# Node slot numbers kept in spare columns of the first node tensor, and PSUM banks awaited in halves

## The chip, the core and the metric

The kernel runs on one core of one Trainium2 chip. The metric is the device time of one execution in microseconds (us). Below, PE is TensorE (matmuls and transposes), DVE is VectorE, ACT is ScalarE, POOL is GpSimd (here elementwise adds, and DMAs that gather or scatter rows by an index), SP is SyncE, which issues the plain DMAs. "128x1024" is 128 partitions of 1024 float32 each.

## What is computed

A stack of four graph layers with residuals and layer norms, over 50,000 nodes and 25,000 edges of width 256, in float32:

```python
x = _layernorm(x + _L0_gnn_ref(x, edge_index, edge_weight, ...))      # weighted GCN, then a two-layer MLP
x = _layernorm(x + _L1_gnn_ref(x, edge_attr_64, src, dst, ...))       # edge attention, 8 heads
x = _layernorm(x + _L2_gnn_ref(x, edge_index, ...))                   # two self-loop attention layers, 4 heads
x = _layernorm(x + _L3_gnn_ref(x, edge_index, edge_weight, ...))      # two GCN blocks, then a projection
```

Each layer ends in a segment sum over the edges' destinations. Only nodes that some edge points to need those sums; for the others a layer is a plain per-node function.

## The kernel before

Nodes are padded to 50,176 = 128 x 392 and edges to 25,088 = 128 x 196. The program sorts the edges by destination and by source, and then runs in stages, each a block in which every engine has its own queue of instructions and semaphores tie them together:

- `sort` (0 to 162 us) and `marks` (to 189 us) sort the keys and derive index tables: `gather_idx` (the source node of each edge), `own_idx` (its destination node), `scatter_idx` (the destination node at the last edge of each destination, out of range elsewhere). `marks` also fills `node_tab_d`, a table in DRAM of two words per node, with each node's own number.
- `first_pass` (1,044 to about 2,740 us) takes all nodes through layers 0 to 2 as if no edge pointed to them after layer 0. It works in 98 groups of 4 tiles of 128 nodes. Three matmuls share the four banks of `ps_h` in turn: product z (lines 1619 and 1621), product a (1632) and product b (1644); between them stand the transposes of z, a and b (1586, 1597, 1608). The queue of PE in one turn of the loop is z, turn z, turn a, a, turn b, b, each for another group. ACT empties the banks of a and b tile by tile (1705, 1714); DVE empties all four banks of z in one instruction (`residual`, 1745), in its queue behind the factors of the three layer norms (1464, 1465, 1727, 1728) and `third_sum` (1764, with the statistics 1447 and 1451). POOL in each turn issues four gathers of `sums` rows (1560), then four DMAs of `place_slots` (line 640 in the first 49 groups, which scatter slot numbers `NP + e` into `node_tab_d`; line 648 in the next 49, which gather edge fields), then adds a bias to `x2` (1570, 128x1024). The node tensor `x1` is stored in rows of 256 floats (1530).
- `project_edges` ("proj", 2,765 to 3,325 us) gathers for each group of 7 edge tiles 7 rows blocks of `x1` by `gather_idx` (1309) and 7 by `own_idx` (1316), multiplies them, and stores the own rows to `x1_own` (1405).
- attention and `sum_edges`, then `slot_pass("gat_in")` (3,782 to 4,203 us), 49 groups of 4 edge tiles: load `x1_own` and `sums` (2095), add (2233), layer norm (`apply`, 1472), transpose (2129), matmul (2141), empty (2191), and store both `x2` (`x_in`) and `h2a` (2104). The queue of PE in a turn is product, then turn; that of ACT is root, flatten (2163), apply, take (2191). The tile of `x2` has two buffers, so `apply` of group g waits until `x2` of group g-2 is stored. POOL adds a bias to `x2` in place after it was transposed, which SP's store waits for, and ahead of each such add it issues four gathers of `find_slots` (677): these read `node_tab_d` at `gather_idx` and give `loc`, the row in which each edge's source stands in the later tables (its slot number if it has one, else its node number).
- `loc` is used from the stage after that on (lines 1170, 1038). The remaining stages are not touched.

The order of the work is written out by hand: `in_slots` and `straight` run a list of (step, lag) pairs for each engine. In `first_pass` the waits in question are:

```python
upto(pe, b_taken, k, GN * (g - 6), GN * NG)      # product z, 1617: all four banks emptied of product b
upto(pe, r1_done, k, g + 5, NG)                  # product a, 1627: residual has emptied all four banks
```

Of the kernel before, what the change touches and what calls it, by code (L numbers as in the profile page):

```python
# [15 lines left out]
P = 128  # L16
# [84 lines left out]
def build(nc, a, out):  # L101
    with ExitStack() as whole:
# [9 lines left out]
        node_tab_d = dram("node_tab_d", (NP, 2), I32)  # L112
# [3 lines left out]
        x1, x3 = dram("x1", (NP, D)), dram("x3", (NP, D))  # L116
# [267 lines left out]
        def sort():  # L384
            with phase("sort") as ph:
# [7 lines left out]
                aux = ph.sb("aux", [P, NT, AUX])  # L393
# [28 lines left out]
                def _(pool):  # L422
# [6 lines left out]
                    nc.gpsimd.memset(aux[:, :, 2:AUX], 0.0).then_inc(aux_set, 1)  # L429

# [34 lines left out]
                @block.scalar  # L465
                def _(act):
                    act.wait_ge(aux_set, 3)
                    act.dma_start(xw.rearrange("(p t) c -> p t c", p=P)[:, :, D:RW], aux[:, :, :]).then_inc(aux_stored, 16)
                    act.wait_ge(aux_stored, 16)
# [42 lines left out]
        def marks():  # L512
            with phase("marks") as ph:
# [9 lines left out]
                fill = ph.sb("fill", [P, NT, 2], I32)  # L523
# [7 lines left out]
                def _(pool):  # L531
                    nc.gpsimd.iota(fill[:, :, 0], [[1, NT]], base=0, channel_multiplier=NT).then_inc(filled, 1)
                    nc.gpsimd.memset(fill[:, :, 1], 0).then_inc(filled, 1)
# [6 lines left out]
                def _(sp):  # L540
# [3 lines left out]
                    sp.wait_ge(filled, 3)  # L544
# [3 lines left out]
                    sp.wait_ge(written, 48)  # L548
# [73 lines left out]
        def place_slots(ph, t, fields):  # L622

            row = ph.sb("slot_row", [P, ET, 2], I32)
# [6 lines left out]
            def begin(pool):  # L631
                nc.gpsimd.iota(row[:, :, 0], [[1, ET]], base=NP, channel_multiplier=ET).then_inc(numbered, 1)
                nc.gpsimd.memset(row[:, :, 1], 0).then_inc(numbered, 1)
# [30 lines left out]


        def find_slots(ph, t):

            loc2 = ph.sb("loc2", [P, ET, 2], I32)
            moved = ph.sem("loc_moved")
            landed = [ph.gather_sem(f"loc_landed{b}") for b in range(7)]  # L670
            batch = 4

            def step(pool, n):
                if n >= 7:
                    pool.wait_ge(landed[n % 7], 16 * batch * (n // 7))
                for c in range(n * batch, (n + 1) * batch):
                    nc.gpsimd.indirect_dma_start(
                        out=loc2[:, c, :], out_offset=None, in_=node_tab_d[:, :],
                        in_offset=bass.IndirectOffsetOnAxis(ap=t["gather_idx"][:, c:c + 1], axis=0)).then_inc(landed[n % 7], 16)

            def end(pool):
                for b in range(7):
                    pool.wait_ge(landed[b], 16 * ET // 7)
                nc.gpsimd.tensor_copy(t["loc"][:, :], loc2[:, :, 0]).then_inc(moved, 1)
                pool.wait_ge(moved, 1)

            return step, end
# [589 lines left out]
        def project_edges(eh, et):  # L1277
# [3 lines left out]
            with phase("proj") as ph:  # L1281
                rows, own = ph.sb("rows", [P, 2, GE, D]), ph.sb("own", [P, 2, GE, D])
# [3 lines left out]
                rows_free = ph.sem("rows_free")  # L1286
# [73 lines left out]
                def _(dve):  # L1360
# [1022 lines left out]
```

## Time and profile before

| | us |
|---|---|
| median of 3 runs | 8050.63 (8042.82 to 8053.69) |
| profiled execution | 8046.19 |
| its span | 8044.4 |
| first pass, first gather to the last work | 1,044 to about 2,740 |
| gat_in | 3,782 to 4,203 |

The profiled execution is one run of the program with the hardware profiler on; its own time lies 1.8 us above its span and 4.4 us under the median. Busy shares over the span are PE 72%, DVE 63%, ACT 51%, POOL 48%; no engine is full over the whole, since the stages have different limits. So the stages are read one at a time.

### The profile page before, as it was taken

The page shows a single profiled execution, that of the slowest core. Times are in us where ns is not written, and L with a number is a line of the kernel's source. Part 1 is how long each engine was busy: PE and PEld are TensorE (multiplying, and loading weights), DVE is VectorE, ACT ScalarE, POOL GpSimd, SP SyncE. Part 2 cuts the span into 40 slices and gives each one's busy share as a digit, 9 for nine tenths or more (in the row PEclk, how much of TensorE's full clock was granted, in tenths as well). Part 3 has the DMA queues.
Part 4 walks back from the last instruction along what each step waited for, and adds up shares of the span by engine and source line. Part 5 has one row for each costly group of instructions (what it writes and reads, how often), then busy time and mean ns, then how long its engine had stood idle before and what let it go on. Part 6 is the DMA issues. An engine that isn't in the chain of part 4 may idle for free. (4 is left out here: it accounts for less than half of the span.)

```text
span 8044.4 us, 104388 instructions
## 1 busy us (share of the span) xinstructions
PE 5777.1 (72%) x26988; PEld 4303.3 (53%) x26988; DVE 5052.0 (63%) x13127; ACT 4097.6 (51%) x8982; POOL 3830.5 (48%) x3414
## 2 busy tenths in 40 slices
PE   0794069889999799577669968899685880483087
PEld 0784047666766577455556645777454550252054
DVE  6100357877777511487547788657787973574398
ACT  0353347777777522144556635556443883354233
POOL 0757767666666276212877501036311227203677
PEclk9997579999999888688889978999887895687588
DMA  4674666666666455375768756787566875796586
GB/s 53 194 241 155 208 182 225 220 220 220 215 222 227 146 193 193 125 237 196 258 234 261 231 178 222 277 277 257 170 232 218 318 261 195 259 328 210 204 315 243
DMA packets 751452, 1774.26 MB, mean 221 GB/s; under 512 B 159564, under 2 KB 345170, under 8 KB 750766
## 3 DMA queue, kind: packets, MB, share of 16 engines
q1 hardware_dynamic: 574366, 1505.15, 53.3%
q0 software_dynamic: 126016, 255.86, 11.9%
q10 hardware_dynamic: 50768, 9.83, 1.0%
q8 instruction: 115, 1.88, 0.1%
q14 instruction: 187, 1.53, 0.1%
HBM read 894.27 MB, written 884.01 MB: 221 GB/s over the span
## 5 line engine op out<-in xcount | busy, mean ns | idle before, releaser
L1885 POOL TENSOR_TENSOR nodes_x<-nodes_x,bp_all 128x512 f32<-128x512 f32 x196 | 248.8, 1271 | 1368.6 <-DVE nodes_x L1985 1207.1
L1560 POOL DMA_INDIRECT first_got<-sums,first_xw_in x392 | 402.8, 1028 | 437.5 <-PE first_ps_t L1586 325.5
L1123 DVE SCALAR_TENSOR_TENSOR sum_run<-sum_run,not_first_d,sum_rows 128x256 f32<-128x256 f32 x588 | 286.1, 487 | 336.3 <-ACT sum_rows L1093 318.2
L1632 PE MATMUL first_ps_h<-wa,first_at 128*128 128x264 f32 x1568 | 391.2, 405 | 102.1 <-DVE first_x_in L1745 85.0
L1621 PE MATMUL first_ps_h<-w,first_zt 128*128 128x256 f32 x1568 | 453.8, 413 | 0.0
L1893 PE MATMUL gat_f_node_h<-w,nodes_t 128*128 128x256 f32 x1536 | 442.0, 411 | 0.0
L1038 POOL DMA_INDIRECT sum_rows<-h3b,loc x196 | 191.1, 975 | 489.6 <-POOLq L177 430.2
L1632 PEld LDWEIGHTS first_ps_h<-wa,first_at 128*128 128x128 f32 x1568 | 303.7, 199 | 169.3 <-issue 66.1
L1146 PE MATMUL sum_carry<-sum_run,carry_mat_d 128*128 128x256 f32 x6 | 3.0, 603 | 535.3 <-DVEq L1126 535.3
L1893 PE MATMUL gat_s_node_h<-w,nodes_t 128*128 128x256 f32 x1080 | 371.8, 476 | 0.0
L1644 PE MATMUL first_ps_h<-wb,first_bt 128*128 128x264 f32 x1568 | 367.0, 388 | 6.3 <-ACT first_h2a_out L1705 5.0
L742 PE MATMUL project_ps_h<-ww,project_vt 128*128 128x256 f32 x1568 | 356.0, 380 | 0.2 <-ACT project_vt L755 0.2
L1472 ACT ACTIVATE nodes_o<-nodes_x,nodes_ln_o_nm,nodes_ln_o_rs 128x256 f32<-128x256 f32 x392 | 213.6, 596 | 273.8 <-DVE nodes_ln_o_nm L1465 273.8
L1170 POOL DMA_INDIRECT gat_f_rows<-h2b,loc x196 | 210.9, 1076 | 293.4 <-POOLq L177 237.5
L1093 ACT ACTIVATE sum_rows<-sum_rows,weight_d 128x256 f32<-128x256 f32 x392 | 162.3, 494 | 364.5 <-DMA sum_rows<-h3a,loc 183.8
L1644 PEld LDWEIGHTS first_ps_h<-wb,first_bt 128*128 128x128 f32 x1568 | 291.5, 191 | 52.2 <-issue 7.3
L2141 PE MATMUL gat_in_ps_h<-wa,gat_in_vt 128*128 128x264 f32 x784 | 229.8, 457 | 124.3 <-ACT gat_in_out_h_out L2191 124.0
L1371 DVE COPY proj_rows_t<-proj_ps_t 128x256 f32<-128x256 f32 x196 | 82.2, 424 | 369.8 <-PE proj_ps_t L1333 196.4
L742 PEld LDWEIGHTS project_ps_h<-ww,project_vt 128*128 128x128 f32 x1568 | 291.7, 191 | 36.2 <-ACT project_vt L755 0.5
L1458 ACT ACTIVATE nodes_ln_o_sd<-nodes_ln_o_mv,eps 128x2 f32<-128x2 f32 x196 | 57.9, 295 | 495.8 <-DVE nodes_ln_o_mv L1451 495.8
L1621 PEld LDWEIGHTS first_ps_h<-w,first_zt 128*128 128x128 f32 x1568 | 271.3, 193 | 69.9 <-issue 2.5
L1893 PEld LDWEIGHTS gat_f_node_h<-w,nodes_t 128*128 128x128 f32 x1536 | 264.6, 192 | 68.0 <-issue 2.0
(476 smaller groups left out, 18208.8 us busy)
## 6 DMA issues: line engine op xcount, KB each, us to landing
sums<-sum_run SPq DMA_DIRECT2D x112, 896.0 KB, 4.2
x<-first_x_out SPq DMA_DIRECT2D x196, 512.0 KB, 6.6
first_xw_in<-xw SPq DMA_DIRECT2D x98, 528.0 KB, 4.7
h2a<-first_h2a_out SPq DMA_DIRECT2D x98, 528.0 KB, 7.5
h2b<-first_h2b_out SPq DMA_DIRECT2D x98, 528.0 KB, 5.6
project_x<-in_x SPq DMA_DIRECT2D x98, 512.0 KB
xw<-project_rows SPq DMA_DIRECT2D x98, 512.0 KB, 3.2
first_x_in<-in_x SPq DMA_DIRECT2D x98, 512.0 KB, 5.8
```

The costliest lines, as they stand in the source:

```text
L742: last = nc.tensor.matmul(ps_h[:, half, j * D:(j + 1) * D], vt[:, s, c, tile * P:(tile + 1) * P], ww1[:, c, :], start=c == 0, stop=c == 1)
L1038: nc.gpsimd.indirect_dma_start(out=rows[:, u, j, :], out_offset=None, in_=source, in_offset=bass.IndirectOffsetOnAxis(ap=index[:, c:c + 1] ...
L1123: st.then(nc.vector.scalar_tensor_tensor(run[:, s, j, :], prev, t["not_first"][:, g * GE + j:g * GE + j + 1], rows[:, u, j, 0:D], ALU.mult ...
L1170: nc.gpsimd.indirect_dma_start(out=rows[:, u, j, :], out_offset=None, in_=table, in_offset=bass.IndirectOffsetOnAxis(ap=t["loc"][:, c:c + ...
L1472: last = nc.scalar.activation(self.dst[:, b % self.dst_depth, j, :], self.src[:, b % self.src_depth, j, :], ACT.Identity, bias=self.nm[:, ...
L1560: nc.gpsimd.indirect_dma_start(out=got[:, b, j, :], out_offset=None, in_=sums[:, :], in_offset=bass.IndirectOffsetOnAxis(ap=xw_in[:, b, j, ...
L1621: last = nc.tensor.matmul(ps_h[:, j, 0:D], zt[:, s, c, j * P:(j + 1) * P], w2[:, c, :], start=False, stop=c == 1)
L1632: last = nc.tensor.matmul(ps_h[:, j, 0:RW], at[:, s, c, j * P:(j + 1) * P], wa[:, c, :], start=c == 0, stop=c == 1)
L1644: last = nc.tensor.matmul(ps_h[:, j, 0:RW], bt[:, s, c, j * P:(j + 1) * P], wb[:, c, :], start=c == 0, stop=c == 1)
L1885: nc.gpsimd.tensor_tensor(x, x, bp_all[:, None, :].broadcast_to([P, self.M, D]), ALU.add).then_inc(self.x3_biased, 1)
L1893: last = nc.tensor.matmul(buf[:, j * D:(j + 1) * D], v[:, c, j * P:(j + 1) * P], w[:, c, :], start=bias is None and c == 0, stop=c == 1)
L2141: last = nc.tensor.matmul(ps_h[:, j, 0:width], vt[:, s, c, j * P:(j + 1) * P], weight[:, c, 0:width], start=bias is None and c == 0, stop= ...
```

## The change

Four things are changed together.

1. The table `node_tab_d` goes. `x1` gets rows of 264 floats (`RW`); column 256 holds the node's slot number, as integer bits. In `sort` POOL fills `aux1` with node numbers and zeros (two instructions) and ACT's queue stores it to the spare columns of `x1`. The scatters of `place_slots` write there. `first_pass` stores `x1` into columns 0 to 255.
2. `project_edges` gathers whole rows of 264 floats, and DVE copies column 256 of the 7 tiles of a group to `loc` (128x7) ahead of its other work; POOL waits for that copy (`placed`) two groups later. The store to `x1_own` takes columns 0 to 255.
3. `find_slots` goes, with its 196 gathers in gat_in; POOL's queue there is the adds alone.
4. In `first_pass` product z waits for each bank by itself, `z_made` and `r1_done` count halves, `residual` is two instructions of 128x512, and product a waits for the first half before its first tile and for the second before its third.

```diff
@@ sort @@
+                    nc.gpsimd.iota(aux1[:, :, 0].bitcast(I32), [[1, NT]], base=0, channel_multiplier=NT).then_inc(aux_set, 1)
+                    nc.gpsimd.memset(aux1[:, :, 1:AUX], 0.0).then_inc(aux_set, 1)
...
-                    act.wait_ge(aux_stored, 16)
+                    act.wait_ge(aux_set, 5)
+                    act.dma_start(x1.rearrange("(p t) c -> p t c", p=P)[:, :, D:RW], aux1[:, :, :]).then_inc(aux_stored, 16)
+                    act.wait_ge(aux_stored, 32)
@@ marks @@
-                    nc.gpsimd.iota(fill[:, :, 0], [[1, NT]], base=0, channel_multiplier=NT).then_inc(filled, 1)
-                    nc.gpsimd.memset(fill[:, :, 1], 0).then_inc(filled, 1)
...
-                    sp.dma_start(node_tab_d.rearrange("(p t) c -> p t c", p=P), fill[:, :, :]).then_inc(written, 16)
@@ place_slots @@
-                        out=node_tab_d[:, :], out_offset=bass.IndirectOffsetOnAxis(ap=t["scatter_idx"][:, c:c + 1], axis=0),
-                        in_=row[:, c, :], in_offset=None, bounds_check=NP - 1, oob_is_err=False).then_inc(written[n % 7], 16)
+                        out=x1[:, :], out_offset=bass.IndirectOffsetOnAxis(ap=t["scatter_idx"][:, c:c + 1], axis=0),
+                        in_=row[:, c, :], in_offset=None, element_offset=D, bounds_check=NP - 1, oob_is_err=False).then_inc(written[n % 7], 16)
@@ project_edges @@
-                rows, own = ph.sb("rows", [P, 2, GE, D]), ph.sb("own", [P, 2, GE, D])
+                rows, own = ph.sb("rows", [P, 2, GE, RW]), ph.sb("own", [P, 2, GE, RW])
...
+                        if g >= 2:
+                            pool.wait_ge(placed, g - 1)
...
+                            dve.wait_ge(landed[s], 16 * GE * (k + 1))
+                            nc.vector.tensor_copy(t["loc"][:, bass.ds((2 * k + s) * GE, GE)], rows[:, s, :, D].bitcast(I32)).then_inc(placed, 1)
...
-                        sp.dma_start(by_edge(x1_own)[:, bass.ds((2 * k + s) * GE, GE), :], own[:, s, :, :]).then_inc(own_stored[s], 16)
+                        sp.dma_start(by_edge(x1_own)[:, bass.ds((2 * k + s) * GE, GE), :], own[:, s, :, 0:D]).then_inc(own_stored[s], 16)
@@ first_pass: store x1, products z and a, residual @@
-                        sp.dma_start(over_nodes(x1)[:, bass.ds(g * GN, GN), :], x1_out[:, b, :, :]).then_inc(x1_stored[b], 16)
+                        sp.dma_start(over_nodes(x1)[:, bass.ds(g * GN, GN), 0:D], x1_out[:, b, :, :]).then_inc(x1_stored[b], 16)
...
-                        upto(pe, b_taken, k, GN * (g - 6), GN * NG)
                         for j in range(GN):
+                            upto(pe, b_taken, k, GN * (g - 7) + j + 1, GN * NG)
...
-                        last.then_inc(z_made, 1)
+                            if j % 2 == 1:
+                                last.then_inc(z_made, 1)
...
-                        upto(pe, r1_done, k, g + 5, NG)
...
                         for j in range(GN):
+                            if j % 2 == 0:
+                                upto(pe, r1_done, k, 2 * (g + 4) + j // 2 + 1, 2 * NG)
...
-                        dve.wait_ge(z_made, g + 1)
-                        nc.vector.tensor_tensor(x_in[:, b, :, :], ps_h[:, :, 0:D], x_in[:, b, :, :], ALU.add).then_inc(r1_done, 1)
-                        dve.wait_ge(r1_done, g + 1)
+                        for h in range(2):
+                            dve.wait_ge(z_made, 2 * g + h + 1)
+                            nc.vector.tensor_tensor(x_in[:, b, 2 * h:2 * h + 2, :], ps_h[:, 2 * h:2 * h + 2, 0:D], x_in[:, b, 2 * h:2 * h + 2, :],
+                                                    ALU.add).then_inc(r1_done, 1)
+                        dve.wait_ge(r1_done, 2 * (g + 1))
@@ gat_in @@
-                        straight(SG, [(lambda k, u: find_step(pool, U * k + u), 0), (add_bias, 0)], U)
-                        find_end(pool)
+                        in_slots(pool, SG, [(add_bias, 0)], U)
```

On PE, in the loop of `first_pass`, these instructions stand from the end of product b to product a before (names: `first_b_taken` is counted up by ACT as it empties each bank of product b, `first_r1_done` by `residual`):

```order
L1644 MATMUL first_ps_h<-wb,first_bt 128x264
L1423 ISA [waits first_z_flat]
L1619 MATMUL first_ps_h<-bias_b,ones 128x256 [waits first_b_taken]
L1621 MATMUL first_ps_h<-w,first_zt 128x256 x2
L1619 MATMUL first_ps_h<-bias_b,ones 128x256
...
L1597 MATMUL first_ps_t<-ident,first_x 128x128 x7
L1632 MATMUL first_ps_h<-wa,first_at 128x264 [waits first_r1_done,first_a_flat]
L1632 MATMUL first_ps_h<-wa,first_at 128x264 x7
```

The same place on PE with the change (its line numbers are other ones):

```order
L1402 ISA [waits first_z_flat]
L1598 MATMUL first_ps_h<-bias_b,ones 128x256 [waits first_b_taken]
L1600 MATMUL first_ps_h<-w,first_zt 128x256 x2
L1402 REGISTER_ALU
...
L1576 MATMUL first_ps_t<-ident,first_x 128x128 x7
L1402 ISA [waits first_a_flat]
L1613 MATMUL first_ps_h<-wa,first_at 128x264 [waits first_r1_done]
L1613 MATMUL first_ps_h<-wa,first_at 128x264 x3
L1402 REGISTER_ALU
L1613 MATMUL first_ps_h<-wa,first_at 128x264 [waits first_r1_done]
L1613 MATMUL first_ps_h<-wa,first_at 128x264 x3
```

No matmul has moved; the first wait is for one bank in place of four, three more waits with a register step each stand inside product z, and product a is cut in two by a second wait.

On POOL, at the start of gat_in, stand before:

```order
L1053 DMA sums<-sum_lead_out,lead_idx_d 25344x256
L998 UNCONDITIONAL_BRANCH
L2057 UNCONDITIONAL_BRANCH
L677 DMA gat_in_loc<-node_tab_d,gather_idx_d 128x2 x4
L2066 TENSOR_TENSOR gat_in_out_x<-gat_in_out_x,gat_all 128x1024
```

The same place on POOL with the change:

```order
L1028 DMA sums<-sum_lead_out,lead_idx_d 25344x256
L973 UNCONDITIONAL_BRANCH
L2038 UNCONDITIONAL_BRANCH
L2047 TENSOR_TENSOR gat_in_out_x<-gat_in_out_x,gat_all 128x1024 x4
L76 UNCONDITIONAL_BRANCH
L76 ISA
L2047 TENSOR_TENSOR gat_in_out_x<-gat_in_out_x,gat_all 128x1024
```

The groups of four gathers ahead of each add are gone, and the adds now stand in a loop.

## Rows read from the trace of the kernel before

**Rows 1.** Stage windows; columns: length, PE, PEld, DVE, ACT, POOL, PEclk, DMA share, GB/s.

```profile
50.00:60.00 10.00, 1.66 (x7) 1.26 (x8) 7.77 (x19) 0.00 (x0) 0.00 (x0) 1.00 0.02 1
3780.00:4203.00 423.00, 274.78 (x1176) 220.94 (x1176) 225.47 (x594) 215.72 (x490) 343.27 (x247) 0.86 0.69 246
```

**Rows 2.** Window of the first pass, only instructions on `first_x_in`: length, DVE, ACT.

```profile
1400.00:2600.00 1200.00, 184.99 (x355) 146.39 (x283) 0.99 0.67 219
```

**Rows 3.** Waits in the first pass (1040 to 2700): us in total, times, longest.

```profile
POOL first_got L1560 <- PE first_ps_t L1586: 325.5, 77, 6.8
...
PE first_ps_h L1632 <- DVE first_x_in L1745: 85.0, 61, 2.3
...
PE first_ps_h L1619 <- ACT first_h2b_out L1714: 44.5, 91, 0.6
```

**Rows 4.** Timeline of the first pass, two turns: start, length, instruction, wait before it.

```profile
1506.24 3.80 PE L1632 MATMUL first_ps_h<-wa,first_at 128*128 128x264 f32 x16 [0.59 <-DVE first_x_in L1745]
...
1514.96 0.28 PE L1619 MATMUL first_ps_h<-bias_b,ones 3*128 3x256 bf16 x1 [0.48 <-ACT first_h2b_out L1714]
...
1515.33 2.92 DVE L1465 SCALAR_TENSOR_TENSOR first_ln_nm<-first_ln_mv,first_ln_rs 128x4 f32<-128x4 f32 x1
...
1515.85 2.38 POOL L1570 TENSOR_TENSOR first_x<-first_x,gat_all 128x1024 f32<-128x1024 f32 x1
...
1519.95 1.04 PE L1586 MATMUL first_ps_t<-ident,first_got 128*128 128x128 f32 x8
...
1522.55 1.19 DVE L1745 TENSOR_TENSOR first_x_in<-first_ps_h,first_x_in 128x1024 f32<-128x1024 f32 x1
...
1523.89 3.80 PE L1632 MATMUL first_ps_h<-wa,first_at 128*128 128x264 f32 x16 [2.03 <-DVE first_x_in L1745]
...
1532.11 2.37 POOL L1570 TENSOR_TENSOR first_x<-first_x,gat_all 128x1024 f32<-128x1024 f32 x1
...
1540.13 3.80 PE L1632 MATMUL first_ps_h<-wa,first_at 128*128 128x264 f32 x16 [0.63 <-DVE first_x_in L1745]
```

**Rows 5.** Timeline near the end of the first pass, where POOL's gathers are over.

```profile
2661.68 3.73 PE L1632 MATMUL first_ps_h<-wa,first_at 128*128 128x264 f32 x16
...
2676.99 3.80 PE L1632 MATMUL first_ps_h<-wa,first_at 128*128 128x264 f32 x16 [0.56 <-issue]
```

**Rows 6.** One line, its instructions: count, min/median/max ns (128x512 from PSUM).

```profile
L1998 DVE TENSOR_TENSOR nodes_x<-gat_f_node_h,nodes_x x96: 678/683/690, 4216.6 to 5747.2; 128x512 f32<-128x512 f32 x96
```

**Rows 7.** Groups by line in gat_in: busy us, mean ns; idle before.

```profile
L2141 PE MATMUL gat_in_ps_h<-wa,gat_in_vt 128*128 128x264 f32 x784 | 229.8, 457 | 124.3 <-ACT gat_in_out_h_out L2191 124.0 <-ACT gat_in_vt L2163 0.3
L677 POOL DMA_INDIRECT gat_in_loc<-node_tab_d,gather_idx_d x196 | 225.7, 1151 | 56.1 <-issue 52.3 <-POOLq L177 3.7
...
L2066 POOL TENSOR_TENSOR gat_in_out_x<-gat_in_out_x,gat_all 128x1024 f32<-128x1024 f32 x49 | 116.3, 2373 | 8.8 <-PE gat_in_ps_t L2129 8.0
```

**Rows 8.** Timeline of gat_in, one turn.

```profile
3907.79 0.36 SPq L2104 DMA_DIRECT2D x_in<-gat_in_out_x  x1
...
3910.46 2.07 ACT L1472 ACTIVATE gat_in_out_x<-gat_in_r,gat_in_ln_nm,gat_in_ln_rs 128x256 f32<-128x256 f32 x4 [3.23 <-DMA x_in<-gat_in_out_x]
...
3912.89 3.83 PE L2141 MATMUL gat_in_ps_h<-wa,gat_in_vt 128*128 128x264 f32 x16 [1.76 <-ACT gat_in_out_h_out L2191]
...
3916.56 1.04 PE L2129 MATMUL gat_in_ps_t<-ident,gat_in_out_x 128*128 128x128 f32 x8
```

**Rows 9.** DMA issues: count, KB each, median us from issue to landing.

```profile
xw<-project_rows SPq DMA_DIRECT2D x98, 512.0 KB, 3.2
...
h2b<-gat_mid_out_h_out SPq DMA_DIRECT2D x49, 528.0 KB, 5.2
...
proj_own<-x,own_idx_d POOLq DMA_INDIRECT x196, 2.7
...
gat_f_rows<-h2a,loc POOLq DMA_INDIRECT x196, 3.8
```

**Rows 10.** Waits in proj (2765 to 3325): us in total, times, longest.

```profile
PE proj_ps_t L1333 <- DMA proj_own<-x,own_idx_d: 40.8, 10, 25.2
```

More of the change, by code:

```diff
@@ L111, in build @@
         edge_pair = dram("edge_pair", (EP, 4), I32)
-        node_tab_d = dram("node_tab_d", (NP, 2), I32)
         sums = dram("sums", (SUM_ROWS, D))
@@ L115, in build @@
         xw = dram("xw", (NP, RW))
-        x1, x3 = dram("x1", (NP, D)), dram("x3", (NP, D))
+        x1, x3 = dram("x1", (NP, RW)), dram("x3", (NP, D))
         x1_own, x2_in, x3_in, x4_in = (dram(n, (EP, D)) for n in ("x1_own", "x2_in", "x3_in", "x4_in"))
@@ L392, in sort @@
                 pair_loaded, paired, pair_stored = ph.sem("pair_loaded"), ph.sem("paired"), ph.sem("pair_stored")
-                aux = ph.sb("aux", [P, NT, AUX])
+                aux, aux1 = ph.sb("aux", [P, NT, AUX]), ph.sb("aux1", [P, NT, AUX])
                 aux_set, aux_stored = ph.sem("aux_set"), ph.sem("aux_stored")
@@ L522, in marks @@
                 first_key = ph.sb("first_key", [P, P])
-                fill = ph.sb("fill", [P, NT, 2], I32)
                 zeros = ph.sb("zeros", [P, D])
@@ L543, in _ @@
                             sp.dma_start(raw[:, n, o, :], sorted_words[o, off:off + EP].rearrange("(p t) -> p t", p=P)).then_inc(loaded, 16)
-                    sp.wait_ge(filled, 3)
-                    sp.dma_start(node_tab_d.rearrange("(p t) c -> p t c", p=P), fill[:, :, :]).then_inc(written, 16)
+                    sp.wait_ge(filled, 1)
                     for r in range(0, 2 * P, P):
                         sp.dma_start(sums[EP + r:EP + r + P, :], zeros[:, :]).then_inc(written, 16)
-                    sp.wait_ge(written, 48)
+                    sp.wait_ge(written, 32)
                 @block.tensor
@@ L622, in place_slots @@
         def place_slots(ph, t, fields):
-            row = ph.sb("slot_row", [P, ET, 2], I32)
+            row = ph.sb("slot_row", [P, ET, 2])
             numbered = ph.sem("slot_numbered")
@@ L631, in begin @@
             def begin(pool):
-                nc.gpsimd.iota(row[:, :, 0], [[1, ET]], base=NP, channel_multiplier=ET).then_inc(numbered, 1)
-                nc.gpsimd.memset(row[:, :, 1], 0).then_inc(numbered, 1)
+                nc.gpsimd.iota(row[:, :, 0].bitcast(I32), [[1, ET]], base=NP, channel_multiplier=ET).then_inc(numbered, 1)
+                nc.gpsimd.memset(row[:, :, 1], 0.0).then_inc(numbered, 1)
                 pool.wait_ge(numbered, 2)
@@ L663, in place_slots @@
             return begin, step, end
[L666 to L687, printed above, removed]
         def projection(ph, ps_t, ps_h, made):
@@ L1285, in project_edges @@
                 ps_t, ps_o, ps_f, ps_e = (ph.ps(n, [P, 2, 512]) for n in ("ps_t", "ps_o", "ps_f", "ps_e"))
-                rows_free = ph.sem("rows_free")
+                rows_free, placed = ph.sem("rows_free"), ph.sem("placed")
                 landed = [ph.gather_sem("landed0"), ph.gather_sem("landed1")]
@@ L1614, in product_z @@
                         if isinstance(k, int):
-                            upto(pe, r1_done, k, g, NG)
+                            upto(pe, r1_done, k, 2 * g, 2 * NG)
                             upto(pe, a_taken, k, GN * (g - 4), GN * NG)
-                        upto(pe, b_taken, k, GN * (g - 6), GN * NG)
                         for j in range(GN):
+                            upto(pe, b_taken, k, GN * (g - 7) + j + 1, GN * NG)
                             nc.tensor.matmul(ps_h[:, j, 0:D], ones3[:, :], bias3["b2"][:, 0:D], start=True, stop=False)
@@ L1638, in product_b @@
                         if isinstance(k, int):
-                            upto(pe, r1_done, k, g + 7, NG)
+                            upto(pe, r1_done, k, 2 * (g + 7), 2 * NG)
                             upto(pe, b_taken, k, GN * g, GN * NG)
@@ L1676, in flat_z @@
                         if later(k, g):
-                            act.wait_ge(z_made, g - 1)
+                            act.wait_ge(z_made, 2 * (g - 1))
                         for c in range(2):
@@ L2041, in slot_pass @@
                 turn_lag, flat_lag, product_lag = lag + 1, lag + 2, lag + 3
-                if kind == "gat_in":
-                    find_step, find_end = find_slots(ph, t)
                 block = ph.block()
```

## The prediction, made before the changed kernel had run

> **What bounds the kernel now.** I read the windows by stage first, since no engine is full over the whole span, then the waits of the two stages that the change touches most, and then their timelines, one turn of the loop at a time.
>
> In the first pass the window from 1400 to 2600 holds 355 instructions on `first_x_in`: one residual and four statistics per group, so 71 groups in 1200 us, 16.90 us each, with the DMA engines 67% busy [rows 2]. The timeline shows what sets that period. Product a starts at 1506.24, 1523.89 and 1540.13: turns of 17.65 and 16.24 us, 33.89 for the pair [rows 4]. PE stood idle before product a each time (2.03 and 0.63 us) until the residual on DVE was done. The residual was late because DVE was: its 128x4 instruction of the norm factors (L1465) lasted 2.92 us and ended at 1518.25, where POOL's bias add (L1570) ended at 1518.23. So DVE is held as long as POOL adds. POOL's add in turn stands behind eight DMA issues that start when PE has turned z, and POOL waited for that 77 times [rows 3]. That closes a chain over two turns, which the rows give piece by piece [rows 4]:
> - product a to the end of turn z: 1506.24 to 1519.95 + 1.04 = 1520.99, that is 14.75 us;
> - from there to the end of POOL's add: 1532.11 + 2.37 = 1534.48, 13.49 us;
> - from there to the next product a but one: 1540.13, 5.65 us (after the other add: 1518.23 to 1523.89, 5.66).
>
> The sum is 33.89, exactly the two turns. Where POOL has no DMAs left, product a follows product a after 15.31 us [rows 5]: that is PE's own limit.
>
> In gat_in POOL is the bound: its gathers take 225.7 us and 56.1 of gaps, its adds 116.3, together 398.1 us or 8.12 per group of 49, in a stage where PE is busy 275 of 423 us [rows 1, 7]. Everything else waits for the add and the store behind it.
>
> **The first pass, part by part.** (a) Product z now waits for one bank. Before, PE waited 0.48 us for the last bank in 91 of 98 groups [rows 3, 4]; the four banks are emptied in order and product z needs 5 us for its four tiles, so the later banks are free in time. Worth 0.48 us in the first piece of the chain. (b) Product a waits for half of the residual. The whole one takes 1.19 us [rows 4], a 128x512 add from PSUM 0.68 [rows 6], so the first half is done 0.51 us earlier, and the second, due 0.7 us later, is covered by the first two tiles of product a (half of 3.80 us). Worth 0.51 us in the last piece. The second instruction costs DVE 2 x 0.68 - 1.19 = 0.17 us per turn; it lies behind the point where PE is released, and DVE waits afterwards for the next norm's root, so I take nothing. (c) Three more waits with a register step each stand in product z and one in product a. Product b has had a wait and a register step in front of each tile all along. I take nothing; the worst that they can do is to eat the 0.48 again. So the pair of turns takes 33.89 - 0.48 - 0.51 = 32.90 us, 16.45 per group, 0.49 less. In the groups outside the window, which run nearer to PE's limit, (a) alone gives about the same. 98 x 0.5 = **49 us**. Both ends: nothing at all, or, if DVE were no longer held, PE's limit of 15.31 - 0.48 = 14.83 us per group. For the range I keep 15 to 95.
>
> (d) The store of `x1` goes out in pieces of 1 KB rather than 4 KB. The store of `xw` has the same pieces and the same row pitch and lands in 3.2 us [rows 9]; the buffer is wanted again only two turns later. Nothing, with DMA at 67%. (e) The scatters of slot numbers keep their size and count (8 bytes per row, same index), so POOL's time stays. That their targets lie 1,056 bytes apart matters only to the landing, and POOL waits for that seven batches later.
>
> **The gat_in stage.** With the gathers gone POOL holds 2.37 us of a group, and another chain is next: `x2` has two buffers, so group g is applied when the store of g-2 has landed. Its pieces [rows 8]: store issued 3907.79 to apply 3910.46, 2.67 us; to product 3912.89, 2.43; to the end of the transposes 3916.56 + 1.04, 4.71; add 2.37 [rows 7]; two handovers, some 0.26. That is 12.44 us for two groups, 6.22 each. But products took 229.8 / 49 = 4.69 us on average [rows 7] and not the 3.83 of this turn, as the granted clock was 0.86 [rows 1]. With that the pair takes 13.3 us, 6.65 per group. Saved: (8.12 - 6.65) x 49 = **72 us**. Bounds: 6.22 per group gives 93 us. From the other side, the stores may land later once the stage moves the same 2.1 MB per group faster; in the next such pass a store of this size landed after 5.2 us [rows 9]. That adds (5.2 - 2.67) / 2 = 1.27, 7.9 per group, and leaves 11 us. Of the two I am nearer to the unchanged landing, since at 6.65 us per group the rate is some 315 GB/s against 246 now, and the queue drains before each store.
>
> **The proj stage.** DVE's copy of 128x7 comes when the rows have landed and before PE's transposes are ready; POOL's wait for it is met a group earlier. Nothing. The gathered rows grow from 1,024 to 1,056 bytes. Rows of that size landed in 3.8 us in a busier stage, against 2.7 here [rows 9]. PE waited for the own rows ten times, once at the start [rows 10]; 1.1 us more on every second group of 28 would be 15 us, on the nine that wait 10. I take **6 us lost**, range 0 to 15. No gain is possible here, as nothing is removed.
>
> **The start.** The second store of spare columns queues behind the first on the same queue. The first is through by 50 us: the DMA share is then 0.02 [rows 1]. The second, as long, ends before 100 us, and the sort stage lasts to 162, so it is covered by DVE's sorting. Without that cover it would cost its 45 us. The fill of the old table was covered by DVE in `marks`. Nothing either way, at most some us if it delays the first loads of keys.
>
> **Sum.** -49 - 72 + 6 = -115 us. Against the profiled execution's 8046.2 that is 7931; the median lies 4.4 above, so **7936 us**.
>
> **The rivals.**
> - *Later landings.* gat_in stays near 7.9 per group, bound by its own stores: 11 us saved there, total -54, 7997 us; with landings between, 7965. For it: the stage would then be the next to be DMA-fed. Against: a queue that drains. 17%.
> - *The first pass gives nothing.* The two waits fall away, but the chain's middle piece takes the gain back, because POOL's add then meets DVE at a later instruction or the added steps on PE cost what they save: -72 + 6, 7985 us. For it: turns of 17.65 and 16.24 alternate, so the point where the two engines meet is not firm. 12%.
> - *DVE slips past POOL.* If the shorter turn lets DVE finish its two-input instructions before POOL's add, the hold is gone and PE's limit of 14.83 decides: (16.90 - 14.83) x 71 + 0.48 x 27 = 160 us in the first pass, total -226, 7825 us. Against: L1465 began at 1515.33, half a microsecond before POOL's add at 1515.85, and was held all the same [rows 4]. 6%.
> - *Slower: the first pass becomes fed by DMA.* The point from which it decides: the DMA engines have 0.67 x 16.9 = 11.3 us of work per group [rows 2], so the 1 KB pieces of `x1` would have to add more than 5.1 us per group to reach 16.45. If they added 7, the period would be 18.3: +1.4 x 98 = 137, less 72, plus 6: +71, 8122 us. Against: the `xw` store with such pieces lands in 3.2 us [rows 9]. 4%.
>
> The Trainium skill, "SBUF — State Buffer", section "Who interferes with whom", says that a DVE instruction with two SBUF inputs and a GpSimd instruction that reads SBUF exclude each other for a whole instruction, and that the one issued first wins. By that rule DVE would have won at 1515.33 and the third rival would be likelier, 7825 us; the row, with POOL's start recorded 0.52 us later and DVE held, speaks for POOL, and the measurement decides.
>
> **How the numbers follow.** The forecast with its bounds has 61%. The range should hold 8 in 10: it reaches from 7870 (95 and 93 saved, less a little in proj) to 8000, which takes in the later landings and the empty first pass, and leaves out the third rival, the slower one and the tails. A measurement of this kernel can tell about 0.2%, 16 us, from no change. Faster by more than that: 0.93. Within: 0.03, where both stages give next to nothing. Slower: 0.04.
>
> **What would show it.** First pass: no wait of PE for `first_h2b_out` before product z; the residual as 196 instructions of about 0.68 us; a wait before product a that is shorter by less than 0.5 us on average; pairs of turns of 32.9 us; L1465 still long and still ending with POOL's add. gat_in: POOL busy near 116 us, PE starting products every 6.65 us, ACT's apply waiting for the store of `x2`, landing 2.7 us. proj: length within 15 us of before. Wrong if gat_in shrinks by less than 30 us, if the DMA share of the first pass passes 0.8, or if L1465 is 0.16 us long throughout.

## The result and the profile after

| | us |
|---|---|
| median of 5 runs, before | 8048.12 (8037.90 to 8053.69) |
| median of 5 runs, with the change | 7948.97 (7934.89 to 7985.57) |
| ratio, 95% interval | 0.9887 (0.9870 to 0.9904) |
| profiled execution, its span | 7985.57, 7983.8 |

The change makes the kernel 1.1% faster, 99 us by the medians. The forecast was 7936, 13 us lower, with the sign right and the time well inside its range. Some of the 99 us may belong to this set of runs: two kernels below that keep the changed loop and the move (shifted_after and deep_x2) gained 77 and 73 us on other chips, with medians of 7953 and 7952, where the kernel before took 8030 and 8025 us in place of 8048. The profiled execution is the slowest of the five, so its stages are compared one by one and not summed to the end. Where the time went, from the first work of each stage in both traces: before `first_pass` 3 us are gone, `first_pass` is 21 us shorter (forecast 49), `proj` 12 shorter (forecast 6 longer), `gat_in` 51 shorter (forecast 72). With 1.5 us given back in the sums between, that is 86 us by the start of the next fetch. 25 of them are lost again in later stages that have the same code, in an execution whose granted clock was 0.851 against 0.859.

**First pass.** The middle of the loop, the same 1000 us of both kernels, only instructions on `first_x_in` (before, then after; columns: length, DVE, ACT, PEclk, DMA share, GB/s):

```profile
1400.00:2400.00 1000.00, 153.73 (x295) 121.48 (x235) 0.99 0.67 219
```

```profile
1400.00:2400.00 1000.00, 157.33 (x354) 122.60 (x237) 0.97 0.67 221
```

A group has five DVE instructions on it before (one residual, four statistics) and six after, so both rows hold 59 groups. Such a count is good to one turn of 17 us, so the records of DVE's jump back at the end of its loop tell more: from 1359.1 to 2484.6 us before and from 1342.7 to 2464.5 after there are 11 rounds of six turns, 102.3 and 102.0 us each. In the middle of the pass the change gained nothing that shows; 13 of the 21 us lie between the first gather and the first jump back, where DVE has run the loop's instructions only once. The waits of the first pass say that its two steps did what they were to do, and that something new stands beside them (after, 1040 to 2680, beside [rows 3]):

```profile
POOL first_got L1539 <- PE first_ps_t L1565: 270.4, 69, 9.1
DVE first_ln_rs L1443 <- ACT first_ln_sd L1437: 173.2, 78, 6.1
...
PE first_ps_h L1613 <- DVE first_x_in L1727: 111.1, 51, 8.5
...
DVE first_ln_rs L1443 <- issue: 73.3, 12, 6.9
```

PE's wait for `first_h2b_out` before product z, 44.5 us in 91 groups [rows 3], has no row any more. The residual is 196 instructions of a median 680 ns. But PE's wait for DVE before product a (L1613, the old L1632) rose from 85.0 to 111.1 us, with a longest of 8.5 in place of 2.3. And DVE waited 12 times, 6.1 us each, with "issue" as the cause: for nothing that the profile shows. No such row exists for the kernel before. The timeline gives one of the twelve (after):

```profile
1540.22 3.83 PE L1613 MATMUL first_ps_h<-wa,first_at 128*128 128x264 f32 x16 [1.09 <-DVE first_x_in L1727]
...
1548.95 0.68 ACT L1437 ACTIVATE first_ln_sd<-first_ln_mv,eps 128x4 f32<-128x4 f32 x3
...
1549.18 2.38 POOL L1549 TENSOR_TENSOR first_x<-first_x,gat_all 128x1024 f32<-128x1024 f32 x1
...
1553.42 0.18 DVE L1443 RECIPROCAL first_ln_rs<-first_ln_sd 128x4 f32<-128x4 f32 x1 [5.71 <-issue]
...
1558.96 6.77 PE L1613 MATMUL first_ps_h<-wa,first_at 128*128 128x264 f32 x16 [3.64 <-DVE first_x_in L1727]
...
1576.83 3.73 PE L1613 MATMUL first_ps_h<-wa,first_at 128*128 128x264 f32 x16
```

ACT's roots were there at 1549.63 and POOL's add was over at 1551.56, yet DVE's reciprocal began at 1553.42. It is the first instruction of the loop's body, and the twelve lie some 102 us apart, six turns, which is one round of the loop (`U` = 6; the first of them at 1349.81, then 1452.34). The turn with it took 18.74 us and the one after, with product a partly at the lower clock (6.77 us in place of 3.83), 17.87. Most other turns took 16.1 to 17.1, on both sides of the forecast 16.45.

The view of the DMA queues has a line that no step of the prediction looked at, the packets that carry instructions. After, 1340 to 2500:

```profile
q14 instruction: 64, 0.52, 0.1%
```

and before, 1360 to 2520:

```profile
q14 instruction: 6, 0.05, 0.0%
```

58 packets more, of 8 KB each, some five per round of the loop. DVE's loop body has 352 instructions after and 334 before, as the trace's records between two branches count them: six turns of one more add, one more wait and one more register step. So the new theory: **DVE's loop no longer fits where the engine keeps its code, and is loaded again in every round**, and DVE stands still at the jump back.

**gat_in.** The lines that answer to [rows 7] and [rows 8] (after: groups by line, then one pair of turns):

```profile
L2121 PE MATMUL gat_in_ps_h<-wa,gat_in_vt 128*128 128x264 f32 x784 | 231.7, 460 | 73.1 <-ACT gat_in_out_h_out L2171 72.7 <-ACT gat_in_vt L2143 0.3
...
L2047 POOL TENSOR_TENSOR gat_in_out_x<-gat_in_out_x,gat_all 128x1024 f32<-128x1024 f32 x49 | 116.5, 2378 | 238.3 <-PE gat_in_ps_t L2109 238.3
L1451 ACT ACTIVATE gat_in_out_x<-gat_in_r,gat_in_ln_nm,gat_in_ln_rs 128x256 f32<-128x256 f32 x196 | 101.6, 589 | 111.6 <-DMA x_in<-gat_in_out_x 110.7 <-DVE gat_in_ln_nm L1444 0.9
```

```profile
3900.84 0.36 SPq L2084 DMA_DIRECT2D x_in<-gat_in_out_x  x1
...
3903.51 2.07 ACT L1451 ACTIVATE gat_in_out_x<-gat_in_r,gat_in_ln_nm,gat_in_ln_rs 128x256 f32<-128x256 f32 x4 [3.06 <-DMA x_in<-gat_in_out_x]
...
3905.60 0.35 SPq L2084 DMA_DIRECT2D x_in<-gat_in_out_x  x1
...
3905.91 5.52 PE L2121 MATMUL gat_in_ps_h<-wa,gat_in_vt 128*128 128x264 f32 x16 [2.92 <-ACT gat_in_out_h_out L2171]
...
3909.94 2.07 ACT L1451 ACTIVATE gat_in_out_x<-gat_in_r,gat_in_ln_nm,gat_in_ln_rs 128x256 f32<-128x256 f32 x4 [1.86 <-DMA x_in<-gat_in_out_x]
...
3912.34 3.83 PE L2121 MATMUL gat_in_ps_h<-wa,gat_in_vt 128*128 128x264 f32 x16
...
3912.38 2.35 POOL L2047 TENSOR_TENSOR gat_in_out_x<-gat_in_out_x,gat_all 128x1024 f32<-128x1024 f32 x1 [6.97 <-PE gat_in_ps_t L2109]
...
3917.58 2.08 ACT L1451 ACTIVATE gat_in_out_x<-gat_in_r,gat_in_ln_nm,gat_in_ln_rs 128x256 f32<-128x256 f32 x4 [2.77 <-DMA x_in<-gat_in_out_x]
```

POOL is down to its adds, 116.5 us, and ACT waits for the landing of `x2` 110.7 us in all: the chain through the two buffers took over, as forecast. But the pair takes 17.58 - 3.51 = 14.07 us and not 13.3. The product on the chain from 3903.51 took 5.52 us, at the lower clock, after PE had stood 2.92 us; for the other of the two buffers the product took 3.83, but the store issued at 3905.60 landed after 4.34 us in place of 2.67. The forecast had one mean product of 4.69 and one short landing for both. The stage moved 284 GB/s against 246 [rows 1] at a DMA share of 0.75.

### The profile page after: what moved, and what is told of

It is laid out like the page before. It is cut to its first block and busy times, and to the rows that moved or that the text cites. A ratio compares the mean times of both kernels' runs of the same rounds, so it can differ in the third digit from the quotient of the medians.

```text
span 7983.8 us, 104940 instructions
## 1 busy us (share of the span) xinstructions
PE 5813.5 (73%) x26988; PEld 4331.3 (54%) x26988; DVE 5022.8 (63%) x13253; ACT 4097.0 (51%) x8982; POOL 3640.9 (46%) x3217
## 5 line engine op out<-in xcount | busy, mean ns | idle before, releaser
L1613 PE MATMUL first_ps_h<-wa,first_at 128*128 128x264 f32 x1568 | 410.7, 420 | 111.6 <-DVE first_x_in L1727 111.1
L1613 PEld LDWEIGHTS first_ps_h<-wa,first_at 128*128 128x128 f32 x1568 | 317.4, 208 | 181.6 <-DVE first_x_in L1727 119.4
L1876 PE MATMUL gat_s_node_h<-w,nodes_t 128*128 128x256 f32 x1080 | 389.8, 495 | 0.0
```

The lines of the kernel that those rows point to most:

```text
L1613: last = nc.tensor.matmul(ps_h[:, j, 0:RW], at[:, s, c, j * P:(j + 1) * P], wa[:, c, :], start=c == 0, stop=c == 1)
L1876: last = nc.tensor.matmul(buf[:, j * D:(j + 1) * D], v[:, c, j * P:(j + 1) * P], w[:, c, :], start=bias is None and c == 0, stop=c == 1)
```

## The experiments

Each ran four to eleven times beside the kernel before on its chip. In the table, groups are those of 1400 to 2400 us, counted as above and rounded; packets are those of instructions in the same window; the change of the median is against before on that chip.

| kernel | ratio (95%) | us | groups | packets |
|---|---|---|---|---|
| the change | 0.9887 (0.9870 to 0.9904) | -99 | 59 | 55 |
| halves_alone | 0.9976 (0.9963 to 0.9988) | -17 | 59 | 55 |
| move_alone | 0.9929 (0.9910 to 0.9947) | -52 | 59 | 5 |
| banks_only | 0.9920 (0.9904 to 0.9937) | -62 | 59 | 5 |
| shifted_after | 0.9909 (0.9894 to 0.9923) | -77 | 59 | 54 |
| shifted_before | 1.0092 (1.0079 to 1.0106) | +75 | 55 | 50 |
| shifted_112_before | 0.9994 (0.9985 to 1.0002) | -8 | 59 | 5 |
| loop_fits | 0.9850 (0.9838 to 0.9863) | -119 | 61 | 5 |
| bias_first_before | 0.9845 (0.9832 to 0.9857) | -126 | 65 | 5 |
| bias_first | 0.9701 (0.9686 to 0.9717) | -241 | 68 | 6 |
| deep_x2 | 0.9904 (0.9889 to 0.9918) | -73 | | |
| all_three | 0.9711 (0.9698 to 0.9724) | -235 | | |
| four_buffers | 0.9604 (0.9591 to 0.9617) | -319 | 68 | 6 |

**The change in two.** halves_alone is the kernel before with part 4, move_alone the changed kernel without it.

> The kernel before with the fourth part of the change alone (product z waits bank by bank, the residual in two halves). Prediction's theory: 0.49 us per group, 49 us less than before, 7999. New theory, from the trace of the changed kernel (64 instruction packets of 8 KB in 1320 to 2480 against 6 before, and 12 waits of DVE of some 6 us before the first instruction of its loop): the loop of DVE, 352 instructions instead of 334 and begun 14 later, is loaded again each time round, which gives most of the gain back; then this kernel has the same 12 waits and some 60 packets, and takes 20 to 25 us less than before, 8025. Rival: the halves give their 49 us and it is the move of the slot numbers (DMA pieces of 1 KB) that costs 28 in the first pass; then 7999 and no such waits.

> The changed kernel with its fourth part undone: only the slot numbers ride in the rows of x1. New theory: first pass as long as before within 5 us, 6 or so instruction packets in its loop, gat_in 51 us shorter, proj the same up to the clock, total 50 to 65 us less than before, 7990. The prediction's own sum would be 66 less, 7982. Rival: the 1 KB pieces of x1 cost in the first pass; then it is 20 or more us longer than before there and the total is above 8005.

The new theory held on both counts: the halves bring the 55 packets with them and gain 17 us, the move has 5 and costs nothing that shows in the first pass (rounds of 102.3 us, as before). Its 52 us are gat_in's. The 1 KB pieces of the `x1` store are cleared. The two parts add up to 69 us, near the 73 to 77 of the kernels with both on other chips.

**Is it the place of the code?** Idle instructions ahead of DVE's loop move it; they add their own short work once, ahead of the loop:

```diff
@@ first_pass, DVE @@
+                    for n in range(64):      # 64 or 112 before the change, 88 or 112 with it
+                        nc.vector.memset(idle[:, n:n + 1], 0.0)
```

> The kernel before with 64 such memsets on DVE ahead of its loop in the first pass. Code-loading theory: its 334 instructions then lie badly, some 60 instruction packets in the loop and 12 waits of DVE of 4 to 6 us at its first instruction; of each 1 to 3 us reach the end, 8048 + 12 to 36 = 8060 to 8084. Rival (only the number of instructions in the loop matters, or nothing of the kind): 8048, 6 packets.

> The changed kernel with 112 memsets of one column each on DVE ahead of its loop in the first pass, which do nothing but move the loop 112 instructions on in DVE's program. Code-loading theory: the 352 instructions then lie so that the loop stays loaded; instruction packets between 1320 and 2480 fall from 64 to under 15, the 12 waits before the loop's first instruction go, six turns take 6 x 16.25 = 97.5 us instead of 102.5, that is 60 us less, 7889. Rival (the long turns come from how DVE meets POOL's add, wherever the code lies): unchanged, 7949, or up to 8 us more for the memsets.

The kernel before, with nothing in its loop changed, lost 75 us by being shifted by 64: 55 groups in place of 59, and 50 packets. That is the theory shown on its own, and twice as dear as the upper end that I had given. DVE's waits in that window say why (shifted_before):

```profile
DVE first_ln_rs L1464 <- ACT first_ln_sd L1458: 129.8, 47, 5.0
DVE first_ln_rs L1464 <- issue: 54.4, 9, 6.4
DVE first_r L1765 <- issue: 26.8, 9, 3.4
```

A second stall per round, inside the body, joins the one at the jump. The shift by 112 of the changed kernel missed: its loop still did not fit, and 54 packets stayed. All four placements agreed with one rule, which then had to foretell two more: with the body's start at s past the edge of a block of 128 instructions and its length L, the loop stays loaded if s + L is at most 384, three blocks. That a packet of 8 KB is such a block is taken and not read from a trace, and so is where the edges lie. The four placements leave 35 to 50 for s in the kernel before: at most 50, as it stays loaded; and above 34, as the changed loop shifted by 112, then at s + 14 + 112 - 128, did not.

> The changed kernel with 88 idle memsets of one column on DVE ahead of its loop in the first pass, in place of 112. The 8 KB instruction packets are 128 instructions of 64 bytes each. With the loop's start at s past such a block's edge and its length L, all four placements so far (334 at 0 and 352 at +14, 334 at +64, 352 at +126, counted from the start before) agree with: loaded once if s + L is within 384, again in each round if not. By that a shift of 79 to 96 makes the 352 fit, and 88 was taken. If so: under 15 instruction packets in the loop instead of 61, and branch to first reciprocal 2.4 us instead of 6; the first pass then shows what the halves are worth, the prediction's 16.45 us per group or a little less instead of 16.98, some 0.55 x 98 = 50 us under the changed kernel, ratio to before 0.983. Rival (a loop of 352 never fits, or place is nothing): 61 packets and ratio 0.9887 to 0.991 as for the changed kernel and its shift by 112.

> The kernel before with 112 idle memsets on DVE ahead of the loop in place of 64 (which cost 75 us). By the rule of three blocks of 128 instructions 334 fit again at this place: 6 instruction packets in the loop, 2.4 us from branch to first reciprocal, and the time of before within 8 us (8025 to 8033), ratio 1.000 to 1.001. Rival (the memsets themselves or any shift cost): 61 packets, ratio 1.009 or more.

Both came as foretold: 88 and 112 idle instructions, 5 packets each, no stall. The second has more idle memsets than the kernel that lost 75 us and is level with before, so the memsets themselves cost nothing that shows. In loop_fits the twelve waits are gone, and product a follows product a as the prediction's chain has it (loop_fits):

```profile
1499.78 2.37 POOL L1550 TENSOR_TENSOR first_x<-first_x,gat_all 128x1024 f32<-128x1024 f32 x1
...
1500.03 2.15 DVE L1444 SCALAR_TENSOR_TENSOR first_ln_nm<-first_ln_mv,first_ln_rs 128x4 f32<-128x4 f32 x1
...
1507.19 3.83 PE L1614 MATMUL first_ps_h<-wa,first_at 128*128 128x264 f32 x16 [1.18 <-DVE first_x_in L1728]
...
1523.38 3.83 PE L1614 MATMUL first_ps_h<-wa,first_at 128*128 128x264 f32 x16 [1.10 <-DVE first_x_in L1728]
```

From the end of POOL's add (1502.15) to product a is 5.04 us, 0.62 less than the 5.66 before; a turn takes 16.19, and 61 groups in 1000 us are 16.4 each. Against move_alone the halves are now worth 0.9929 - 0.9850 = 0.79%, some 64 us. The reload took about half of that back in the changed kernel (0.9887 against 0.9850, some 30 us), and more in halves_alone, which kept 17.

The Trainium skill, "Runtime: NRT & Kernel Launch", section "Instruction fetch mechanics", says that most engines hold 512 instructions, refilled in blocks of 16 KiB, and that a taken branch whose target is outside what is held waits for a fetch. The stall at the jump agrees with it (6.1 us at the first instruction, 12 times). By its sizes the changed loop shifted by 112 would fit wherever the loop before fits and the changed one does not; the run has 54 packets there, so here the measurement decides: packets of 8 KB, and placements that agree with three blocks of 128.

**The two steps of the first pass apart.** banks_only has the residual and product a whole again.

> The changed kernel with the residual and product a whole again; product z still waits bank by bank. DVE's code is that of the kernel before (334 instructions at the old place). By the prediction's step (a) the 0.48 us in front of product z is worth 0.24 per group in the coupled turns: 24 to 30 us under the kernel with the slot numbers alone (ratio 0.9929 to before), so 0.990 and a first pass of 16.8 per group in place of 17.07. With step (b) on top it was 16.40. Rival: only both together work, since POOL's add meets DVE at the same instruction; then 17.07 and ratio 0.993.

The measured step from move_alone is 0.0009, inside both intervals, and 59 groups stay 59. The 24 us forecast for product z's wait alone don't appear. PE's waits in 1400 to 2400 say where they went: 27.9 us before product z are gone, but those before product a are 91.2 in place of 74.3, and PE is busy 908.7 us in place of 897.8, at a granted clock of 0.97 in place of 0.99. With the residual's half they do. What is not settled is how the 64 us split when both are there.

**POOL's order.** In the prediction's chain POOL's add stands behind eight DMA issues and meets DVE's factors. Four of those DMAs can go behind it:

```diff
-                    straight(NG, [(gather, 0), (place, 0), (add_bias, 7)], U)
+                    straight(NG, [(gather, 0), (add_bias, 7), (place, 0)], U)
```

> The kernel before with POOL's order in the first pass changed alone: gathers, bias add, then the DMAs of place_slots. If the hold of DVE by POOL's add is all that kept the first pass above PE's limit, it takes 15.31 us per group there (rows of before near the end of the pass), (17.05 - 15.3) x 78 = 136 us less than before, ratio 0.983, and the halves then add 0.48 x 98 = 47 to it (0.9701 with all parts). Rival: without the halves DVE's residual stays late whatever POOL does: 16.5 or more per group, ratio above 0.990.

> The same as the kernel with 88 memsets, and POOL's order in the first pass is gathers, bias add, then the four DMAs of place_slots, in place of the add last. Theory: DVE's factors (128x4) are then no longer held by POOL's 2.37 us, the two-turn chain through POOL is gone, and PE's own limit decides: 14.8 to 15.3 us per group as at the end of the pass, 70 to 100 us less than with the 88 memsets alone. Rival: the add now holds another two-input instruction of DVE (the mix or the second sum) that is as much on the path, then the turns stay at 16 to 16.5 us and the total within 15 us.

Without the change the new order takes 126 us off the kernel before; on loop_fits it takes another 123. The instruction that POOL's add had held is short in every turn. In 1400 to 2400 us, in before and with the order alone (columns: count, then min/median/max ns):

```profile
L1465 DVE SCALAR_TENSOR_TENSOR first_ln_nm<-first_ln_mv,first_ln_rs x174: 161/161/2987, 1413.6 to 2385.7; 128x4 f32<-128x4 f32 x174
```

```profile
L1465 DVE SCALAR_TENSOR_TENSOR first_ln_nm<-first_ln_mv,first_ln_rs x195: 161/161/232, 1409.7 to 2394.6; 128x4 f32<-128x4 f32 x195
```

In before 41 of the 174 were held, 79 us more in all than at 0.16 us each. PE in the same 1000 us, in before, with the order alone, and with the order on loop_fits (columns: length, PE, PEld, DVE, ACT, POOL, PEclk, DMA share, GB/s):

```profile
1400.00:2400.00 1000.00, 897.53 (x4461) 694.86 (x4461) 795.85 (x2349) 754.73 (x1704) 618.29 (x529) 0.99 0.67 219
```

```profile
1400.00:2400.00 1000.00, 968.64 (x4945) 759.46 (x4944) 766.24 (x2601) 835.23 (x1887) 749.91 (x585) 1.00 0.73 243
```

```profile
1400.00:2400.00 1000.00, 1000.00 (x5130) 789.03 (x5130) 792.27 (x2768) 858.33 (x1956) 776.71 (x607) 1.00 0.77 253
```

In the last of them PE is busy for all of it and its turn is 14.83 us (bias_first):

```profile
1507.94 3.73 PE L1614 MATMUL first_ps_h<-wa,first_at 128*128 128x264 f32 x16
...
1513.55 2.37 POOL L1550 TENSOR_TENSOR first_x<-first_x,gat_all 128x1024 f32<-128x1024 f32 x1
...
1517.10 0.16 DVE L1444 SCALAR_TENSOR_TENSOR first_ln_nm<-first_ln_mv,first_ln_rs 128x4 f32<-128x4 f32 x1
...
1522.77 3.73 PE L1614 MATMUL first_ps_h<-wa,first_at 128*128 128x264 f32 x16
```

That is the 15.31 - 0.48 of the third rival to the hundredth. L1444 is 0.16 us long, as POOL's add now falls into DVE's wait for the roots. So the hold of DVE by POOL was what kept the pass above PE's limit. DVE's `third_sum` also reads what the add writes, but four groups later, and no wait of DVE for POOL stands among the waits of the first pass before or after.

**The buffers of gat_in.**

```diff
-                turns = {n: 4 if n == "out" else 2 for n in stores}
+                turns = {n: 4 if n == "out" or kind == "gat_in" else 2 for n in stores}     # deep_x2: only x2
```

> The changed kernel with four buffers in place of two for the tile of x2 in gat_in, and nothing else. Theory: the chain through the two buffers sets the 7.03 us per group there (in the trace a pair takes 14.07: landing 2.67, apply to product 2.40, product 5.52 at the lower clock, transposes, add 2.35). With four it goes, ACT no longer waits for the landing of x2, and the next limit is PE, busy 284 us in 49 groups, 5.8 each, or DMA, 0.75 x 7.2 = 5.4: 6.1 to 6.4 per group, 30 to 45 us less than the changed kernel, ratio to before 0.984. Rival (gat_in is by now bound by its DMAs or by PE's clock): within 8 us of the changed kernel, ratio 0.9887, and the wait moves to the loads or to the product.

> Shift by 88, bias add ahead of place_slots, and four buffers for x2 in gat_in together. The stages are apart, so the gains should add: the time of bias_first less what deep_x2 shows against the changed kernel, by the theories 35 us less than bias_first. If the three sum to less, one of them moves work into the next stage.

> bias_first (shift by 88, bias add ahead of place_slots) with four buffers in gat_in for both stored tiles, x2 and h2a. With four for x2 alone the wait moved: ACT waited 80.8 us in 41 groups for the landing of h2a, which also has two buffers. Theory: with both the landings are off the path and PE (busy 256 to 285 us in 49 groups, 5.3 to 5.8 each by its clock) decides: 5.9 to 6.2 per group in place of 6.85, gat_in 295 us long in place of 330, total 30 us under bias_first, ratio 0.9665. Rival: the DMAs (share 0.80 at 330 us, so 264 us of work) or DVE's copy of the scores keep it at 6.6 or more, total within 12 us of bias_first.

Four buffers for `x2` alone gave nothing that can be measured, with either first pass. The wait for its landing was gone, but another of the same kind had its place (deep_x2, gat_in):

```profile
ACT gat_in_out_h_out L2171 <- DMA h2a<-gat_in_out_h_out: 80.8, 41, 4.3
```

`h2a` has two buffers too. With four for both, gat_in fell from 330 to 248 us and the kernel to 7714 us (7696.54 to 7720.57), 319 us under before: faster than both kernels. The whole stage (four_buffers):

```profile
3603.00:3851.00 248.00, 229.15 (x1160) 190.01 (x1159) 183.25 (x554) 205.77 (x477) 113.51 (x48) 0.99 0.98 391
```

My forecast of 295 us was too careful twice. The granted clock was 0.99, where PE no longer stood 2.9 us ahead of its products. And the DMAs, which I had at 264 us of work from their share, moved 391 GB/s at a share of 0.98: the share of busy time at a low rate had overstated the work. They look like the bound now: PE is busy 229 of the 248 us, and DVE waits for its loads in 37 of the groups (38.0 us).

## Why the prediction was right, and where it was wrong

- **What bounds the kernel.** Right in both stages. The chain over two turns through POOL's add is shown by the change of order, which removes it and leaves PE's 14.83 us. POOL as the bound of gat_in is shown by the rows after.
- **(a), product z waits for one bank.** The wait went (no row). As a step of its own it gave nothing measurable (banks_only), where the text took half of the 49 us. With POOL's order alone changed it is the one wait that PE has left (31.4 us in the 65 groups of 1400 to 2400), so there it has something to give.
- **(b), the half residual. This is the step that failed**, in its last sentence: "The second instruction costs DVE 2 x 0.68 - 1.19 = 0.17 us per turn; it lies behind the point where PE is released ... so I take nothing". Its duration costs nothing that shows. Its place in the code does: with its wait and register step it makes the loop 18 instructions longer and its beginning 14 later, and DVE's code is loaded again twelve times. The term was 49 us; 21 were seen in the trace and 17 with the halves alone. With the loop in place the term is some 64, beyond the forecast and inside its bounds of 15 to 95. The pairs of turns, forecast at 32.9, are 34.0 with the change and 32.7 in loop_fits (a sixth of 11 rounds, twice).
- **(c), waits and register steps on PE.** Nothing was taken and nothing shows; no run has them alone. The same kind of step on DVE was not looked at.
- **(d), (e), pieces and scatters of `x1`.** Nothing, as taken: DMA share 0.67 before and after, landing of the scatters not waited for, move_alone level in the first pass. The slower rival never came near.
- **gat_in.** Mechanism right, term mis-sized: 72 forecast, 51 in this trace. The five other traces with two buffers and the move have 314 to 346 us from first to last product where before has 395, by the clock that they were granted (0.97 in the shortest, 0.87 in the longest), so 49 to 81 us. The landings did not stay at 2.67 for both stores; of the rival of later landings a part came true.
- **proj.** 6 us lost were forecast, 12 gained in the trace, but traces with the old code of that stage have 534 to 551 us and those with the new 531 to 548. Nothing on either side that can be told; PE's wait for its own rows stayed (43.0 us in 10, before 40.8). "No gain is possible" holds for the mechanism, not for two single executions.
- **The start.** 3 us shorter; the second store of spare columns raised the DMA share of the sort from 0.44 to 0.82, and DVE's sorting covered it.
- **The sum** came within 13 us partly by luck. In the trace its two larger terms were too big by 28 and 21 us. Against that, proj came out 12 us shorter where 6 longer was forecast, the start 3 shorter, and the median of these five runs lies further under before than kernels with the same loop and move reached on other chips (99 against 77 and 73). The total is right and so are the two stages that the time comes from; the sizes are not.
- **The rivals.** "The first pass gives nothing" is what the loop did, by another mechanism than it named; over the whole pass 21 us were left, and its 7985 us was not reached. "DVE slips past POOL" had nearly the right price (160 us in the first pass; 185 between before and bias_first, by the traces) for the wrong trigger: it takes an order of POOL's queue, not a shorter turn.

## What to carry to other kernels

An instruction added to a loop can have two costs, as on DVE here: its duration, and what it does to the place and length of the loop's code. Compare the instruction packets per round of a loop before and after, and look for a wait without a cause at the loop's first instruction; if it is there, moving the loop or taking some instructions out of it can be worth more than the edit itself. Where an engine is held by another one's long instruction, try another order of the second engine's queue before shortening the first. When one two-buffer chain is lifted and nothing changes, look for its twin: here only both together paid.

## What was not expected of the hardware

- A loop of DVE with 352 instructions was loaded again each round at two of its three places (no shift and shift 112) and not at the third (shift 88); one with 334 at one of three (shift 64). Each reload was about five packets of 8 KB; the jump back then took some 6 us to the first reciprocal in place of 2.4. All six placements agree with a room of three blocks of 128 instructions; no run tried another length.
- 64 instructions that do nothing, ahead of a loop, cost this kernel 75 us, and 112 nothing.
- gat_in moved 391 GB/s at a DMA share of 0.98 with four buffers, where it had moved 297 at 0.80 with two (bias_first).
